# Moving one expert matmul of each iteration: from between the transposes and the fourth product to ahead of the first state product

**Trace summary.** The page is one execution under the profiler, slowest core; times in us unless marked ns, Lnnn a source line. Parts: engine busy times, 40 slices in busy tenths (PEclk is TensorE's granted clock), DMA queues, the critical chain, the costliest instruction groups (busy, mean ns, idle before and its releaser), DMA issues. The chain is left out here.

```text
span 266.6 us, 9500 instructions; the slowest of 8 cores (266.3 to 266.6 us)
## 1 busy us (share of the span) xinstructions
PE 259.0 (97%) x2829; PEld 252.8 (95%) x2829; DVE 225.1 (84%) x1093; ACT 158.3 (59%) x655; POOL 190.6 (72%) x481
## 2 busy tenths in 40 slices
PE   7999999999999999999999999999999999999993
PEld 7879899999999999999999999999999999999782
DVE  3999867988989798998999798998898696868876
ACT  1479484666566655666566655665566655654293
POOL 4138857796779867796779877796779867575773
PEclk9999999999999999999999999999999999999997
DMA  6999600000000000000000000000000000000000
GB/s 154 288 339 339 243 0 2 2 2 2 12 1 15 2 0 14 2 12 4 12 0 14 5 0 12 2 12 2 11 5 12 0 4 12 2 12 1 12 14 20
DMA packets 4226, 10.68 MB, mean 40 GB/s; under 512 B 720, under 2 KB 2768, under 8 KB 3280
## 3 DMA queue, kind: packets, MB, share of 16 engines
q1 hardware_dynamic: 4176, 10.07, 12.3%
HBM read 9.02 MB, written 1.05 MB: 38 GB/s over the span
## 5 line engine op out<-in xcount | busy, mean ns | idle before, releaser
L430 POOL TENSOR_TENSOR pair<-prod 128x256 f32<-128x256 f32 x62 | 45.0, 727 | 28.5 <-DVE prod L971 26.7
L1483 PE MATMUL e_bank<-w_hi,xt_hi 128*128 128x256 f16 x240 | 64.1, 273 | 0.0
L1483 PE MATMUL e_bank<-w_hi,xt_lo 128*128 128x256 f16 x240 | 63.0, 273 | 0.0
L1483 PE MATMUL e_bank<-w_lo,xt_hi 128*128 128x256 f16 x240 | 61.8, 273 | 0.0
L409 POOL TENSOR_TENSOR xt_lo<-xt,xt_hi 128x256 f16<-128x256 f32 x63 | 42.2, 670 | 12.1 <-ACT xt L599 10.3
L593 ACT ACTIVATE xt_hi<-t_bank 128x256 f16<-128x256 f32 x63 | 24.1, 382 | 40.5 <-PE t_bank L1361 40.4
L586 ACT ACTIVATE xs<-x_all,shift,root 128x256 f32<-128x256 f32 x64 | 37.7, 594 | 6.9 <-DVE shift L860 6.9
L1448 PE MATMUL chain_bank<-state_vr,xt 128*128 128x80 f32 x256 | 41.5, 260 | 0.0
L971 DVE TENSOR_TENSOR prod<-e_bank,gate 128x512 f32<-128x512 f32 x59 | 40.2, 682 | 0.9 <-PE e_bank L1483 0.4
L1448 PEld LDWEIGHTS chain_bank<-state_vr,xt 128*128 128x128 f32 x256 | 37.7, 191 | 0.1
L1462 PE MATMUL chain_bank<-err,xs 128*128 128x32 f32 x252 | 35.5, 239 | 0.0
(11 more groups left out here) (171 smaller groups left out, 805.6 us busy)
## 6 DMA issues: line engine op xcount, KB each, us to landing
x_all<-x_rows SPq DMA_DIRECT2D x7, 1024.0 KB, 18.9
out_rows<-z_sum SPq DMA_DIRECT2D x15, 64.0 KB, 1.7
x_all<-x_rows SPq DMA_DIRECT2D x2, 256.0 KB, 3.7
x_all<-x_rows SPq DMA_DIRECT2D x1, 512.0 KB, 6.8
w_raw<-experts SPq DMA_DIRECT2D x1, 512.0 KB, 8.6
bias_state<-small SPq DMA_DIRECT2D x1, 104.5 KB, 4.4
out_rows<-z_sum SPq DMA_DIRECT2D x2, 32.0 KB, 1.5
```

Of the source, the lines that this page charges most:

```text
L430: nc.gpsimd.tensor_tensor(pair[:, j % 3].rearrange("p e c -> p (e c)"), prod[:, j % 3, 0:half].rearrange("p e c -> p (e c)"), prod[:, j % ...
L1483: ins = nc.tensor.matmul(bank[:, own, :], x, w[:, own, :], start=(piece == 0), stop=(piece == PIECES - 1), skip_group_check=True)
```

**Timings so far.**

| what | before |
|---|---|
| time, median of 3 (lowest, highest) | 269.06 us (268.7, 271.5) |
| span of the profiled execution (its cores: 266.3 to 266.6) | 266.6 us |
| TensorE matmuls busy | 259.0 us, 97% |
| TensorE weight loads busy | 252.8 us, 95% |
| VectorE busy | 225.1 us, 84% |
| GpSimd busy | 190.6 us, 72% |
| ScalarE busy | 158.3 us, 59% |
| mean granted TensorE clock, die 0 / die 1 | 0.999 / 0.997 |

**Computes.**

```python
xn = layernorm(x)                                    # (8, 1024, 256)
v = xn @ Wkv[256:].T + bkv[256:]
def step(W, (xt, vt)):                               # over the 1024 steps
    y = xt @ W.T
    gW = 2 / (8 * 256) * ((y - vt).T @ xt)
    return W - eta * gW, y
s = scan(step, W0, (xn, v))
gate = top 6 of softmax(xn @ router_w.T + router_b), made to sum to 1
out = sum over the 16 experts of (xn @ expert_w[e]) * gate[e]
result = x + s * silu(out + EPS * sum(top_p))
```

**Change tried.** In every iteration of the steady loop, piece 0 is issued ahead of `memory_half(k, 0)`, piece 1 between the two halves, and piece 2 ahead of the transposes. No piece is left between the transposes and `product4`. The pieces keep their own order, and the number of instructions stays the same.

```diff
@@ -1693,13 +1693,13 @@
                     piece = AHEAD + n
                     experts(k - EXPERT_LAG + piece // PIECES, piece % PIECES)
 
+                beside(0)
                 memory_half(k, 0)
-                beside(0)
+                beside(1)
                 memory_half(k, 1)
-                beside(1)
+                beside(2)
                 if chunk(k + TURN):
                     transposes(k + TURN)
-                beside(2)
                 product4(k + PROD4)
                 beside(3)
                 errors(k)
```

**Predicted.** TensorE's issue was taken to bound the steady loop, with matmuls busy for 97% of the span. No work is removed; 0.01 us of lateness left in each of 56 iterations adds 0.6 us, giving 269.6 us, range 267.7 to 273.0.

**Effect.** New time over old: 1.011, so slower.

| what | before | after |
|---|---|---|
| time, median (lowest to highest), 6 executions each | 268.99 us (268.49 to 271.5) | 272.16 us (271.36 to 273.64) |
| ratio, 95% interval | | 1.011 (1.0067 to 1.0153) |
| spans of the cores in the profiled execution | 266.3 to 266.6 us | 269.0 to 269.9 us, core 4: 271.9 us |
| TensorE, matmuls busy | 259.0 us, 97% | 261.6 us, 96% |
| granted TensorE clock, die 0 / die 1 | 0.999 / 0.997 | 0.995 / 0.997 |

The kernel became 1.1% slower. Seven cores of the profiled execution grew by 2.5 to 3.4 us. In two of the six executions after the change one core stood out like this, at 271.9 us, which lifts the time of the slowest core.

The account below looks back on a forecast made before the run.

Parts of the forecast that it names:

- central figure: Steady loop: overlap hides most lateness, about 0.01 us of an iteration is left, 0.6 us over 56 iterations, giving 269.6 us.
- The margin and its size: Errors' weight load behind VectorE's residual: margin falls from 0.16 to 0.05 us, so with 0.11 latency the load comes 0.06 late.
- How much of the lateness hides: At the errors' weight load: the piece still running hides most of the 0.06 us, leaving about 0.01 us per iteration.
- The copy of prod4 on ScalarE: Ahead of product8's weight load: margin falls from 0.14 to 0.03 us, perhaps 0.08 late if the assumed 0.11 latency holds.
- The boundary of single-precision matmuls: State product no longer follows a single-precision matmul, but product4 now follows the transposes; taken as even.
- the other side: At the state product: a light matmul hides its weight load, margins hold, 0.02 us less per iteration, 1.1 us, 268.0 us.

**Why the prediction was right in direction and range, and too low in its central figure.**

It was forecast that the kernel gets a little slower, 269.6 us with 267.7 to 273.0; measured were 272.16 us. A loss of over 1%, as it came with 1.1%, had been given a chance of 0.22, and a time within 1% 0.72. The central figure held about a sixth of the loss, 0.5 to 0.6 us of 3.2.

**The main cause.** The residual reaches TensorE too late. The change issues the second state product one expert piece (0.11 us) later, VectorE's residual follows it, while the errors' matmul that needs the residual keeps its place. In every iteration read, of the loop's 56, the errors' weights load 0.06 to 0.07 us behind the start of the piece ahead of them, and their step grew from 0.146 to 0.199 us. Moving only the second state product by one piece gave the same step of 0.199 us and 273.11 us against 269.06; moving it by two pieces gave 278.67 us, with a load 0.17 us late; moving only the transposes gave 269.01 us against 269.14, no loss.

**The margin and its size: right.** It was reckoned that the margin between the residual's end and the weight load falls from 0.16 to 0.05 us, below the 0.11 us between the two where the wait binds, so that the load is 0.06 late. The changed kernel shows a residual's end at 148.02 and a load at 148.13, with its piece at 148.07.

**How much of the lateness hides: the step that failed.** It was taken, without a row for it, that overlap with the running piece hides most of it and leaves 0.01 us of an iteration, 0.6 us in all. Hardly anything hid: 0.053 us were left, 0.053 x 56 = 3.0 us. Charged whole, the forecast's own 0.06 x 56 = 3.4 us would have given 272.4 us. Errors stream only 32 columns; from the start of their weight load to the next piece's matmul it is 0.25 us before, after, and with the load 0.17 late. The reading of this, which no run isolated, is that for such a short matmul the weight loads are the path that TensorE's order runs on, and the piece ahead covers the load only if the load starts with it. The Trainium skill, TensorE: Matmul & The Clock Gate, section Back-to-back issue gap, says that the spacing of matmuls in a stream is set by both the load and the matmul. The trace agrees: at errors the distance that stays the same, 0.25 us, is the one that begins with the load.

**The copy of prod4 on ScalarE: harmless.** The prediction gave this wait a margin of 0.03 us and up to 0.08 of lateness, with a latency of 0.11 that it called assumed. With only the transposes late, the load came 0.05 to 0.06 us behind the copy's end, 0.02 late, and the period stayed at 3.751 us. The latency of the wait on VectorE did not carry over, and product8 absorbed the 0.02.

**The boundary of single-precision matmuls: taken as even, in truth a small gain.** Behind a piece instead of behind the fourth power's sum, a state product takes 0.185 instead of 0.192 us in the mean of the two, which is 0.014 us of an iteration and 0.014 x 56 = 0.8 us in all; with the second product late and no piece ahead of the first the period was 3.809 us instead of 3.795, the same 0.014; product4 behind the transposes costs 0.169 instead of 0.167, next to nothing. This is near the 1.1 us that the prediction gave to the other side, which would have decided the sign had the margins held: the central figure took neither the gain nor the whole loss, and its direction came from the wait. Net: 3.0 - 0.8 + 0.005 x 56 = 2.5 us in the loop, of 3.2 us between the medians. The other 0.7 us were not traced; single cores that ran 2.5 us longer in two of the six executions are part of what the slowest core shows.

**What to carry to other kernels.**

In a kernel whose busiest engine never waits, reckon each reordering as a change of margins: for every result that comes back from another engine, the time from its end to the weight load (not the matmul) that needs it, less the latency that a binding wait of the same two engines shows. If the remainder is negative, charge it nearly whole for every iteration, unless a trace shows slack behind the load: here errors, with 32 columns, passed on 0.05 of 0.06 us, while product8, with 64, took up 0.02. Look for such a stall in the distances between starts and in who waits on the other side, as the list of waits can be blank.

**What the runs showed of the hardware.**

- From VectorE's end to a waiting weight load of TensorE it is 0.11 to 0.12 us (147.78 + 0.24 to 148.13; with the second product two pieces late 151.93 + 0.24 to 152.29); from ScalarE's end it was 0.05 to 0.06 us (151.80 to 151.86, with only the transposes late). The two ends are those that the profile gives.
- A distance between an end and a start is a latency only where that wait binds: the same pair on ScalarE and TensorE stood 0.10 us apart (148.59 to 148.69, in the changed kernel) where TensorE's order held the load back.
- The record of a matmul can start sooner behind its weight load when the load is late: 0.11 us for errors before the change, 0.05 after it, 0.03 with the load 0.17 us late. The distance from the load to the next matmul, 0.25 us in all three, is the steadier measure.
- Two single-precision matmuls of 80 columns that touch took 0.41 to 0.42 us, and 2 x 0.185 with an expert piece of 256 half-precision columns ahead of each.
- The Trainium skill, TensorE: Matmul & The Clock Gate, section LDWEIGHTS (loading the stationary operand), gives P / 1.2 ns for a weight load of P columns; by it the estimate for 128 columns is 107 ns. The rows agree in the distances, with 0.10 to 0.11 us from an undelayed load's start to its matmul (151.68 to 151.79). A single record of the errors' single-precision load lasts 0.19 us, longer than that figure, and two of them overlap to 0.30.
